# A recurrent-attention kernel with its cyclic step order replaced on every engine

### Which function is being tuned?

```python
xn = layernorm(x)                                    # (2, 512, 256)
q, k, v = [silu(conv4(xn @ W)) for W in (Wq, Wk, Wv)]  # 16 heads of 128
g = -exp(A_log) * softplus(xn @ Wfa @ Wfb + dt_bias)
beta = sigmoid(xn @ Wb)
q, k = l2norm(q) * D ** -0.5, l2norm(k)
# for each head, for each time t:
S = S * exp(g_t)[:, None]
u = (v_t - k_t @ S) * beta_t
S = S + k_t[:, None] * u[None, :]
o_t = q_t @ S
s = (rmsnorm(o) * o_norm_w * sigmoid(xn @ Wga @ Wgb)) @ Wo
out = x + s * silu(moe(xn))
```

### Which lines change?

The order of the steps in the loop bodies of TensorE, VectorE, ScalarE and GpSimd is another one, and so is the head that each step works on. The steps themselves, their semaphores, buffers and sizes are the same. TensorE's body now holds steps of heads i-2 to i-6 (before, i to i-5). Five of the six inverse rounds and all four solve steps of a head now fall into one pass of the loop each; before, each of the two chains was cut over two passes. On ScalarE the steps that need the softplus, silu and log/exp tables now alternate in another sequence. SyncE issues the four reloads in the order gate-up, out, projections, down with other head offsets. The rest is the rewriting of loops and guards (`again`, `once`). VectorE's part is cut below to the steps spoken of.

```diff
@@ -214,15 +214,15 @@
         def loaded(eng, slots, u):
             eng.wait_ge(slots[u % 2], 16 * (u // 2 + 1))
-        def refill(load, u):
-
-            if 2 <= u < HEADS:
-                load(u)
-
         def run(step, u, *part):
             if 0 <= u < HEADS:
                 step(u, *part)
+
+        def once(step, i, at):
+
+            if i == at:
+                step()
@@ -322,6 +322,9 @@
                 after(sp, "out_project", u - 2)
                 sp.dma_start(wo[:, u % 2, :], wout[u * P:(u + 1) * P, :]).then_inc(d_wo[u % 2], 16)
+            def again(load, u):
+                run(load, u if u >= 2 else -1)
+
             load_projections(0)
             sp.dma_start(wsh_sb, wshared).then_inc(d_pw, 16)
             sp.dma_start(wr_sb, wrouter).then_inc(d_pw, 16)
@@ -342,11 +345,11 @@
             load_down(1)
             load_out(0)
             load_out(1)
-            for i in range(2, HEADS + 6):
-                refill(load_out, i - 5)
-                refill(load_gate_up, i - 2)
-                refill(load_down, i - 4)
-                refill(load_projections, i - 2)
+            for i in range(HEADS + 14):
+                again(load_gate_up, i - 10)
+                again(load_out, i - 14)
+                again(load_projections, i - 9)
+                again(load_down, i - 11)
             sp.wait_ge(end_v, END_OUT)
             sp.dma_start(out, xn[:, 3, :]).then_inc(d_out, 16)
             sp.wait_ge(d_out, 16)
@@ -635,56 +638,53 @@
             for i in range(HEADS + 6):
-
-                run(solve, i - 4, 2)
-                run(expert_gate_up, i - 2, 1)
-                run(grow, i - 4, 2)
-                run(out_project, i - 5)
-                run(project_v, i - 1, 1)
-                run(old, i - 4, 3)
-                run(inv_w, i - 3, 4)
-                run(level, i - 3, 6)
-                run(inv_t, i - 3, 4)
-                run(solve, i - 4, 3)
-                run(project_k, i - 1, 0)
-                run(expert_gate_up, i - 2, 0)
-                run(read_out, i - 4)
-                run(inv_w, i - 3, 5)
-                run(level, i - 2, 0)
-                if i == 2:
-                    finish_prologue()
-                run(norms, i - 2)
-                run(inv_t, i - 3, 5)
-                run(inv_x, i - 3)
-                run(level, i - 2, 1)
-                run(inv_w, i - 3, 6)
-                run(turn_v, i - 2)
-                run(level, i - 2, 2)
-                run(inv_t, i - 3, 6)
-                run(turn_o, i - 4)
-                run(project_k, i - 1, 1)
-                run(turn_k, i - 3)
-                run(solve, i - 3, 0)
-                if i == 2:
-                    clear_inverse()
-                run(inv_w, i - 2, 1)
-                run(level, i - 2, 3)
-                run(inv_t, i - 2, 1)
-                run(grow, i - 3, 0)
-                run(project_z, i - 1)
-                run(old, i - 3, 1)
-                run(project_q, i - 1)
-                run(solve, i - 3, 1)
-                run(inv_w, i - 2, 2)
-                run(level, i - 2, 4)
-                run(inv_t, i - 2, 2)
-                run(grow, i - 3, 1)
-                run(project_v, i, 0)
-                run(expert_down, i - 3)
-                run(old, i - 3, 2)
-                run(inv_w, i - 2, 3)
-                run(level, i - 2, 5)
-                run(inv_t, i - 2, 3)
+                run(level, i - 4, 4)
+                run(solve, i - 5, 0)
+                run(inv_t, i - 4, 1)
+                run(out_project, i - 6)
+                run(project_z, i - 3)
+                run(grow, i - 5, 0)
+                run(inv_w, i - 4, 2)
+                run(level, i - 4, 5)
+                run(inv_t, i - 4, 2)
+                run(old, i - 5, 1)
+                run(project_v, i - 2, 0)
+                run(solve, i - 5, 1)
+                run(inv_w, i - 4, 3)
+                once(finish_prologue, i, 2)
+                run(level, i - 4, 6)
+                run(inv_t, i - 4, 3)
+                run(grow, i - 5, 1)
+                run(project_v, i - 2, 1)
+                run(old, i - 5, 2)
+                run(expert_gate_up, i - 3, 1)
+                run(solve, i - 5, 2)
+                run(inv_w, i - 4, 4)
+                run(level, i - 3, 0)
+                run(norms, i - 3)
+                run(inv_t, i - 4, 4)
+                run(grow, i - 5, 2)
+                run(expert_down, i - 5)
+                run(expert_gate_up, i - 3, 0)
+                run(project_k, i - 2, 0)
+                run(old, i - 5, 3)
+                run(inv_w, i - 4, 5)
+                run(level, i - 3, 1)
+                run(solve, i - 5, 3)
+                run(inv_x, i - 4)
+                run(inv_t, i - 4, 5)
+                run(read_out, i - 5)
+                run(project_k, i - 2, 1)
+                run(inv_w, i - 4, 6)
+                run(level, i - 3, 2)
+                run(turn_v, i - 3)
+                run(turn_k, i - 4)
+                once(clear_inverse, i, 2)
+                run(inv_t, i - 4, 6)
+                run(level, i - 3, 3)
+                run(project_q, i - 2)
+                run(turn_o, i - 5)
+                run(inv_w, i - 3, 1)
         @block.vector
         def _(ve):
@@ -964,74 +964,72 @@
-            for i in range(HEADS + 6):
...
-                run(turn_t, i - 2, 0)
...
-                run(inverse, i - 3, 6)
...
-                run(state, i - 3, 0)
-                run(inverse, i - 2, 1)
...
-                run(right, i - 3, 1)
-                run(turn_t, i - 2, 1)
-                run(conv_q, i - 1, 1)
-                run(conv_q, i - 1, 2)
-                run(conv_q, i - 1, 3)
...
-                run(inverse, i - 2, 2)
-                run(state, i - 3, 1)
-                run(turn_t, i - 2, 2)
...
-                run(right, i - 3, 2)
...
-                run(conv_k, i - 1, 1)
...
-                run(conv_k, i - 1, 2)
-                run(inverse, i - 2, 3)
-                run(conv_k, i - 1, 3)
...
-                run(turn_t, i - 2, 3)
-                run(state, i - 3, 2)
...
-                run(decay, i - 1)
-                run(right, i - 3, 3)
...
-                run(inverse, i - 2, 4)
-                run(turn_t, i - 2, 4)
-                run(conv_v, i, 1)
-                run(conv_v, i, 2)
...
-                run(conv_v, i, 3)
-                run(queries, i - 1, 1)
...
-                run(eps_n, i - 1)
-                run(inverse, i - 2, 5)
...
-                run(scale_n, i - 1)
-                run(queries, i - 1, 2)
...
-                run(inverse, i - 1, 0)
+            for i in range(HEADS + 5):
+                run(right, i - 5, 3)
+                run(conv_v, i - 2, 3)
...
+                run(queries, i - 3, 2)
...
+                run(inverse, i - 4, 5)
...
+                run(inverse, i - 3, 0)
...
+                run(turn_t, i - 3, 0)
...
+                run(inverse, i - 4, 6)
...
+                run(conv_k, i - 2, 1)
...
+                run(inverse, i - 3, 1)
+                run(conv_q, i - 2, 1)
...
+                run(conv_q, i - 2, 2)
...
+                run(turn_t, i - 3, 1)
+                run(conv_k, i - 2, 2)
...
+                run(conv_q, i - 2, 3)
+                run(state, i - 4, 0)
+                run(conv_k, i - 2, 3)
...
+                run(inverse, i - 3, 2)
+                run(right, i - 4, 1)
+                run(turn_t, i - 3, 2)
...
+                run(state, i - 4, 1)
+                run(inverse, i - 3, 3)
+                run(turn_t, i - 3, 3)
+                run(right, i - 4, 2)
...
+                run(decay, i - 2)
+                run(conv_v, i - 1, 1)
+                run(queries, i - 2, 1)
+                run(eps_n, i - 2)
...
+                run(inverse, i - 3, 4)
+                run(state, i - 4, 2)
+                run(turn_t, i - 3, 4)
+                run(scale_n, i - 2)
...
+                run(conv_v, i - 1, 2)
@@ -1254,40 +1252,39 @@
-            for i in range(HEADS + 6):
-                run(gate_exp, i - 2)
-                run(copy_u, i - 3, 2)
-                run(silu_kq, i - 1)
-                run(copy_w, i - 2, 4)
-                run(square, i - 1)
-                if i == 1:
-                    finish_prologue()
-                run(copy_u, i - 3, 3)
-                run(tap_v, i)
-                run(silu_v, i - 1)
-                run(expert_silu, i - 1)
-                run(out_square, i - 3)
-                run(copy_w, i - 2, 5)
-                run(out_log, i - 3)
-                run(log_n, i - 1)
-                run(copy_x, i - 2)
-                run(out_rms, i - 3)
-                run(quads, i - 2)
-                run(half_n, i - 1)
-                run(copy_w, i - 2, 6)
-                run(copy_o, i - 3)
-                run(copy_k, i - 2)
-                run(copy_u, i - 2, 0)
-                run(copy_w, i - 1, 1)
-                run(copy_v, i - 1)
-                run(plus_z, i)
-                run(tap_q, i)
```

(197 more changed lines are left out.)

### What does the profiler show before the change?

How to read it: one execution, slowest core, us unless ns; L and a number is a source line. 1 busy time by engine, 2 the same in 40 slices (tenths; PEclk the granted TensorE clock), 3 DMA queues, 4 the chain that set the end, 5 groups by cost and what they waited for, 6 DMA issues and landing times.

```text
span 517.0 us, 23947 instructions; the slowest of 8 cores (500.7 to 517.0 us)
## 1 busy us (share of the span) xinstructions
PE 434.7 (84%) x9875; PEld 329.2 (64%) x9875; DVE 317.7 (61%) x1097; ACT 300.8 (58%) x676; POOL 139.3 (27%) x267
## 2 busy tenths in 40 slices
PE   1977289979798979999979999797979799898873
PEld 1544257757576757777757777575767677676652
DVE  3335246857659674959585848577675748585522
ACT  3264436747476756767656757475756737584222
POOL 2021023322324231414132323224232323342100
PEclk9995667979789987989797969698988959795756
DMA  8003902020203030303030120203030301010000
GB/s 223 27 1 80 249 4 84 9 101 13 106 4 115 4 115 3 101 19 117 3 113 6 50 67 13 105 15 106 4 115 4 114 3 35 3 35 3 13 1 11
DMA packets 15003, 28.34 MB, mean 55 GB/s; under 512 B 1200, under 2 KB 8624, under 8 KB 14896
## 3 DMA queue, kind: packets, MB, share of 16 engines
q1 hardware_dynamic: 14896, 26.81, 17.1%
HBM read 26.64 MB, written 0.16 MB: 52 GB/s over the span
## 4 chain that ended last, share of the span: by engine, by line
PE 67%; issue 11%; DVE 9%; ACT 7%; DMA 3%; SPq 3%; POOL 0%; ACTq 0%; DVEq 0%
PE FB L377 6%; PE FB L369 6%; PE LV L435 5%; PE CHB L538 4%; PE IA L467 4%; PE FB L573 4%; PE IA L491 4%; PE IA L481 3%; DVE kq L715 3%; PE ACC L581 3%; PE CHB L548 3%; PE FB L363 3%; PE CHB L527 2%; PE FB L509 2%; DVE act_v L706 2%
## 5 line engine op out<-in xcount | busy, mean ns | idle before, releaser
L1325 POOL TENSOR_TENSOR kq<-kq,tot 128x256 f32<-128x256 f32 x96 | 68.4, 712 | 296.0 <-PE LV L435 184.7
L1058 ACT ACT_TABLE_LOAD x68 | 87.2, 1283 | 1.9 <-PEq L1441 0.7
L773 DVE TENSOR_TENSOR KpQ<-KpQ,tot 128x320 f32<-128x320 f32 x96 | 45.3, 472 | 56.0 <-PE LV L435 55.9
L435 PE MATMUL LV<-KpQ,kq 128*32 128x16 f32 (+1 forms) x2560 | 44.2, 202 | 23.7 <-issue 11.5
L435 PEld LDWEIGHTS LV<-KpQ,kq 128*32 128x32 f32 x2560 | 34.3, 127 | 32.2 <-issue 21.4
L369 PE MATMUL FB<-xT,wpc 128*128 128x512 f32 x64 | 46.4, 819 | 0.0
L377 PE MATMUL FB<-xT,wpc 128*128 128x512 f32 x64 | 35.6, 642 | 11.1 <-DMA wpc<-wproj 6.8
L1189 ACT ACTIVATE U<-CHB,scal 128x128 f32<-128x128 f32 x64 | 23.4, 366 | 35.8 <-PE CHB L538 35.8
L706 DVE SCALAR_TENSOR_TENSOR act_v<-FB,wpc,act_v 128x511 f32<-128x511 f32 (+2 forms) x48 | 35.8, 746 | 10.5 <-ACT act_v L1101 8.5
L573 PEld LDWEIGHTS FB<-xT,gu 128*128 128x128 f32 x256 | 33.2, 196 | 7.7 <-issue 7.6
L1148 ACT ACTIVATE Ws<-IA 128x64 f32<-128x64 f32 x64 | 14.4, 225 | 37.7 <-PE IA L467 37.1
(11 more groups left out here) (175 smaller groups left out, 978.9 us busy)
## 6 DMA issues: line engine op xcount, KB each, us to landing
wpc<-wproj SPq DMA_DIRECT2D x16, 518.0 KB, 5.9
gu<-wgu SPq DMA_DIRECT2D x16, 512.0 KB, 3.9
dw<-wdown SPq DMA_DIRECT2D x16, 256.0 KB, 5.3
wbc<-route_rows SPq DMA_DIRECT2D x2, 1024.0 KB, 14.1
wo<-wout SPq DMA_DIRECT2D x16, 128.0 KB, 2.0
xw<-x SPq DMA_DIRECT2D x1, 512.0 KB, 4.3
pro<-wab SPq DMA_DIRECT2D x1, 256.0 KB, 5.7
mask<-masks SPq DMA_DIRECT2D x1, 224.0 KB, 7.1
```

The lines of the kernel that those rows point to most:

```text
L435: m = mm(packed(bank[block_of(b), at:at + n * HT], n, s), k[:, c, b, :], seconds(q[:, c:c + n, b, :], s), start=True, stop=True)
L773: tt(q, q, by.to_broadcast([P, (EXT - lo) // (2 * s), s]), ALU.mult).then_inc(done[f"queries{l}"], 1)
L1058: ac.preload_act_table_set(name)
L1325: tt(k, k, by.to_broadcast([P, hi // (2 * s), s]), ALU.mult).then_inc(done[f"keys{l}"], 1)
```

### How fast was the old version?

| | before |
|---|---|
| time, median of 3 | 514.67 us (512.46 to 519.57) |
| the profiled execution | span 517.0 us on the slowest core (500.7 to 517.0 over the eight) |
| TensorE busy, weight loads | 434.7 us (84%), 329.2 us (64%) |
| VectorE, ScalarE, GpSimd busy | 317.7 us (61%), 300.8 us (58%), 139.3 us (27%) |
| chain that ended last | PE 67%, issue 11%, VectorE 9%, ScalarE 7%, DMA 3%, SPq 3% |
| weight loads, KB each and median us to landing | wproj 518.0, 5.9; wgu 512.0, 3.9; wdown 256.0, 5.3; wout 128.0, 2.0 |

### What did the forecast say?

TensorE's stream and its interruptions bound the kernel; ScalarE's 21.4 us per head becomes the new floor. At 24.8 us per head, 3.0 us less times 16 saves 48 us, giving 467 us, between 438 and 503.

### Did it help?

Run time went down by 5.1%.

| | before | after |
|---|---|---|
| time, median of 4 | 517.12 us (512.46 to 524.72) | 490.06 us (487.03 to 493.70) |
| ratio | | 0.949, 95% interval 0.938 to 0.960 |
| the profiled execution | span 517.0 us | span 485.0 us |

What follows compares the result with a forecast made beforehand.

Steps and rivals of the forecast that it cites:

- One head takes 27.8 us: Steady part of the kernel before: one head lasts 27.8 us, from 341.04 to 368.82.
- TensorE waits 2.0 us for the query's taps and the gate: 339.03 to 341.04: TensorE waits while a projection's tap, three convolution taps and the gate run before the next value projection.
- The issue stall: Near 354: TensorE waits 2.1 us in "issue" while four weight reloads run together; should shrink but hardly vanish.
- The first hole: TensorE's 2.0 us wait before the next value projection; should close with some ten steps placed after the query projection.
- the 0.7 us: Near 354: TensorE's wait for the norms' scalar; should close with a dozen steps between the norms and level 1.
- the clock loss: After the holes near 354: clock 0.52 for 5 us, 0.85 for 7 us, costing 3.4 us; part returns with shorter holes.
- Six table loads instead of four: ScalarE's list per head: 2.6 us more, from at most 18.8 to 21.4 us, the new floor.
- The way to a slower kernel that the prediction named: TensorE waits on ScalarE in many short holes, clock stays low: 29 us per head, about 535 us; slower by over 2%: 0.10.
- 24.8 us per head, 3.0 us less, times 16: Whole kernel: each head 3.0 us shorter, 48 us in all; filling and draining stay about as they are.

### Why the direction was right and the reasons mostly weren't

**The main cause.** The new order of the steps no longer lets TensorE's holes (times without a matmul in progress) meet its smallest matmuls with no projection between them, and so the clock stays high. TensorE is idle for 2.6 us per head before and after, but its time at 1.2 GHz fell from 8.0 to 0.85 us per head, the same matmuls took 22.7 instead of 25.2 us, and the period of a head went from 27.7 to 25.35 us. What shows it: in the new kernel a single key projection (0.86 us) moved from between two holes to ahead of them, with no work added and no more idle time, brought back 7.0 us per head at the low clock, and the kernel took 516.5 us, 0.990 of the old kernel beside it instead of 0.949. In the old kernel, with its weight reloads left out (later heads then compute with the wrong weights), a key projection placed in the stretch of small matmuls, with a repeat of it in its old place, took the time from 0.974 to 0.870 of the old kernel and the low clock from 6.8 us per head to none; that edit also closed the holes of the stretch, so 0.9 of the 2.9 us per head that it gained are idle time. The length of the holes alone doesn't decide: without reloads the old order fell to the low clock after a stretch of small matmuls with a single hole of 0.75 us, while the new one kept 1.00 across two holes of 2.08 us together with a projection between them.

**What the equal idle time hides.** The old order's 2.55 us per head held about 0.9 us that went away with the reloads, and the new order's 2.58 us are mostly two waits for ScalarE, 0.82 and 1.26 us. With the reloads left out of both kernels the old one took 501.2 us and the new one 493.1 us, a lead of 1.6% instead of 5.1%. So the new order gains at two places, the clock and the stalls beside the reloads, and gives the second gain back to ScalarE.

**The clock, once per head.** In the old kernel the low clock set in 89 times in the 96 head periods traced (twelve on each of eight cores), in the new one 21 times. The Trainium skill, in "TensorE: Matmul & The Clock Gate", section "HAM oscillation", tells of a matmul kernel that drops to the low clock at every one of its tiles, since a wait follows each short run of work; the traces agree with that shape, once per head in the old order.

**"One head takes 27.8 us."** Right: 27.7 us in the middle of the eight cores.

**"TensorE waits 2.0 us for the query's taps and the gate."** Wrong. The chain of waits ran over ScalarE and VectorE there, while TensorE worked. A window of the kernel before over these 5 us has it busy for 4.87:

```profile
336.00:341.00 5.00, 4.87 (x166) 3.85 (x158) 2.98 (x13) 4.44 (x11) 1.58 (x2) 0.93 0.02 5
```

The hole that this chain ends in was 0.18 us per head. A chain tells what released what, not that an engine stood still.

**"The issue stall comes with the reloads; their new places shrink it."** Half right in its first part, wrong in its second. Without any reload the old kernel took 501.2 instead of 514.6 us and its idle time fell by 0.9 us per head, so the bursts did lengthen the stalls. Three of the four reloads run there, not all four: the output weights had been issued 5 us earlier (346.39 against 351.14 us). But the new loop of reloads alone left the old kernel at 520.5 us, with stalls of up to 3.5 us, and the old loop in the new kernel gave 489.1 us with no stall over 1.8 us. The new kernel gains nothing without reloads (493.1 us). Neither exchange of loops put a burst on the small matmuls of the new order, so the runs don't show what that would cost there.

**"The first hole and the 0.7 us close."** The 0.7 us wait for the norms did, though seven steps stand between the norms and level 1 in the new list and not a dozen. The 2.0 us were no hole, and the total didn't fall. Two waits for ScalarE came in its place, 0.82 us before the read-out and 1.26 us before the value transposes, in every head. Both chains hold a table load. With the value's silu moved beside the experts' silu, which saves one load, the second hole went and the time fell by a further 2.8 points.

**"With shorter holes part of the clock loss returns."** This was the right term under the wrong condition. I had priced the loss at 3.4 us of 27.8, given the part that returns no size, and tied it to the length of the holes. 2.5 us of busy time per head came back, the whole gain of the period, with the idle total unchanged; the place of the holes beside small matmuls counted.

**"Six table loads instead of four raise ScalarE to 21.4 us per head."** Right in size: 101 loads instead of 68 at 1.283 us, and 341.5 / 16 = 21.3 us busy. It wasn't the bound of the period of 25.35 us, but two of the loads stood in TensorE's two holes. The way to a slower kernel that the prediction named, waits for ScalarE in every head, did come, 2.08 us per head, but the clock didn't stay low with them and the 535 us weren't reached.

**"24.8 us per head, 3.0 us less, times 16: 467 us."** The 24.8 us was near the 25.35 us by luck: I closed holes that hadn't been there or were replaced by others, and nearly all of my 3.0 us came from them, while the measured 2.3 us came from the clock. The factor failed. Only the twelve periods in the middle gained their 2.3 to 2.6 us each, 31.5 us on the slowest cores; the filling was 7.4 us shorter and the draining 6.9 us longer. With 2.3 us times 12 instead of 3.0 times 16 the sum would have been 28 us, and the measured change is 27 us. The 490 us lies inside the range of 438 to 503 us.

**What stays open.** Which measure of TensorE's activity the chip goes by wasn't isolated; the runs show only that the place of holes among small matmuls decides. How much of the gain of the placed projection comes from closing holes and how much from its width wasn't separated, nor was it placed without the repeat. Why draining grew by 6.9 us wasn't tried.

### What carries over to other kernels?

Read the granted clock stretch by stretch before counting holes: two schedules with the same idle time can differ by 5% when one of them puts its holes beside its smallest matmuls. Where such a stretch exists, move a full-width matmul that is ready into it, if need be with a repeat where it stood, and look whether the low clock after it goes away. Count as TensorE's hole only what its own timeline shows as idle, and multiply a gain per pass by the number of full passes, not by the number of items.

### What did the runs show that I had not expected?

- A kernel with more work ran faster: 0.86 us more matmul per head and a projection placed among the small matmuls, 501.2 to 455.4 us.
- The order of two neighbouring steps of TensorE was worth about 4 points of the time (0.949 against 0.990 of the kernel before).
- TensorE's instructions seem to come late. On its slowest core the old kernel has eight stalls for which the profile shows no cause, of 2.1 to 3.8 us, with reloads in flight; without reloads one of 2.3 us was left on the slowest core and the others there were under 2 us. In each of the eight a packet of the instruction queue q8 landed 1.3 to 1.6 us before TensorE went on; that TensorE waited for it is inferred from these times. The profile's page counts 80 packets and 1.31 MB on q8, 16 KB each. The Trainium skill ("Runtime: NRT & Kernel Launch", "Instruction fetch mechanics") has instructions arrive in such 16 KiB blocks at a cost "mostly hidden"; the block size agrees with the trace, and by this inference the cost isn't hidden in the old kernel.
